# Attention and experts on eight cores: expert rows turned by TensorE, six p buffers, spread fillers, another front

### Which function is being tuned?

```python
xn = layernorm(x)
q, k, v = split(xn @ w_qkv.T)                  # 16 heads of 64
att = softmax(causal(q @ k.T / 8)) @ v @ w_out.T
logits = xn @ wr + br
vals, idx = top_k(logits, 2); gates = softmax(vals)
y_e = gelu(xn @ w1[e] + b1[e]) @ w2[e] + b2[e] # 4 experts, hidden 4096
c_e = gelu(b1[e]) @ w2[e] + b2[e]
ffn = sum over the two chosen e of gate * (y_e - c_e + sum(c))
out = x + att + ffn
```

### What does the change do?

Six parts. (1) DMA transposes of expert rows go; TensorE turns each gathered tile against the identity into a PSUM tile, and VectorE copies it to `xg`. For the first expert they are fillers in attention; for the others they stand at fixed places of the step before. (2) p has six buffers; the two new ones lie in memory that changes owner during attention. (3) Fillers are paced over all 288 steps with due times, instead of pair by pair. (4) The inverse of the softmax sums is split in three pieces on ScalarE, put at different steps. (5) The logit of a tile is one VectorE instruction, not two halves, and one every third step; routing operations are cut smaller. (6) In the front, half of wv is loaded first, x from the third tile on waits for it, groups rotate over four PSUM banks rather than two, and b1 comes laid out and isn't turned.

```diff
+    p_mov = [[at(f"p{n}_{i}", [128, 1024], BF16, o + 2048 * i) for i in range(2)]
+             for n, o in enumerate((o_wv, o_cat + 28672, o_qk))]
+    def p_of(i):
+        if i % NP < 4:
+            return p_fix[i % NP]
+        return p_mov[sum(i >= m for m in P_MOVE)][i % NP - 4]
 def act_exp(a, i):
     a.wait_ge(s_qk, i + 1)
-    if i >= 4:
-        a.wait_ge(s_av, i - 3)
+    if i >= NP:
+        a.wait_ge(s_av, i - NP + 1)
...
+        want = max(0, int(round(total * min(1.0, cum / all_))) - pops, need(i + 7))
+        if i >= 2 and is_first(i - 2):
+            n_a[j], _ = pull(min(2, want))
+        n_b[j], end = pull(want - n_a[j] if i >= 2 and is_last(i - 2) else (want - n_a[j]) // 2)
+        n_c[j], end = pull(want - n_a[j] - n_b[j])
...
+    def turned(f, e_, u, hc):
+        at_ = {(0, 7): 0, (0, 8): 1, (0, 9): 2, (0, 12): 3, (0, 13): 4, (0, 14): 5, (1, 2): 6, (1, 3): 7, (1, 4): 8}
+        t = at_.get((u, hc), 9)
+        return t if e_ < NE - 1 and t < (9 if f else 8) else None
-    def sp_expert_rows(s, f, e_):
-        for t in range(9 if f else 8):
-            m = rows_before(f, e_) + t
-            s.wait_ge(s_gb[m % 3], 16 * (m // 3 + 1))
-            sp_rows(s, e_, t, xstB[m % 3]).then_inc(s_xt[m % 3], 16)
 def pool_expert_rows(g, st, e_, ts):
     for t in ts:
         m = rows_before(st.half, e_) + t
         if m >= 3:
-            g.wait_ge(s_xt[m % 3], 16 * (m // 3))
+            g.wait_ge(s_tr, m - 2)
         pool_gather(g, st.tile_q(e_, t), xstB[m % 3], s_gb[m % 3])
+    def pe_turn(t, st, e_, tile, step):
+        f = st.half
+        m = rows_before(f, e_) + tile
+        t.wait_ge(s_gb[m % 3], 16 * (m // 3 + 1))
+        if m >= 2:
+            t.wait_ge(s_xe, m - 1)
...
+        for dc in range(NDC):
+            i = t.matmul(PY[m % 2][:, dc * 128:(dc + 1) * 128], xstB[m % 3][:, dc * 128:(dc + 1) * 128],
+                         identb[:], start=True, stop=True)
+        i.then_inc(s_tr)
 def pe_ffn(t, st):
...
             for hc in range(16):
+                tile = turned(f, e_, u, hc)
+                if tile is not None:
+                    pe_turn(t, st, e_ + 1, tile, step)
                 b = hc // 4
...
+    def dve_turned(v, f, e_, tile):
+        m = rows_before(f, e_) + tile
+        v.wait_ge(s_tr, m + 1)
+        v.tensor_copy(bass.AP(xg[e_ % 2], tile * 128, [[8 * XS, 128], [XS, 8], [1, 128]]),
+                      PY[m % 2].rearrange("p (c t) -> p c t", t=128)).then_inc(s_xe)
...
 def pool_prog(g):
-    g.memset(ident[:], 1.0)
+    g.dma_start(wv[0][:, 0:2048], wv_h.ap()[0, :, 0:2048]).then_inc(s_wva, 16)
+    g.dma_start(wv[0][:, 2048:4096], wv_h.ap()[0, :, 2048:4096]).then_inc(s_wv[0], 16)
...
-            if i == 7 * PER_PAIR:
-                g.wait_ge(s_g, PLACE[("q", 7, 3)] + 1)
+            if i == kq_done(7)[0]:
+                g.wait_ge(s_g, kq_done(7)[1] + 1)
                 for b in range(4):
                     pool_w1(g, 0, b)
```

More of the change, by code:

```diff
@@ L53 @@
 LAST_N = np.cumsum([is_last(i) for i in range(N_ST)]).tolist()
[L56 to L72, removed]
+LOG_PIECES = [(ts, k) for ts in range(NTS) for k in range(NE)]
+ROUTE = ("logits", "max", "cmp", "mask", "gate", "gate2", "gate3")
+LATE = ("cum", "slot", "slot2", "high", "low", "scr", "B0", "B1", "B2", "B3", "B4",
+        "A0a", "A0b", "A1a", "A1b", "A2a", "A2b", "A3a", "A3b")
+N_LOG = 3 * len(LOG_PIECES) - 2
+STEP_LATE = N_LOG + 11
+NP = 6
+P_MOVE = (198, 252)
+I_GATHER = 234
 def tile_groups():
@@ L84, in tile_groups @@
     n_front = len(order)
-    size = {"k": 8, "q": 8, "v": 8, "o": 8, "rank": 1, "list": 16}
-    todo, done, at = [], set(order), [0]
+    size = {"k": 8, "q": 8, "v": 8, "o": 8, "rank": 1, "list": 16, "x": 4}
+    due, free = {}, {}
+    for hp in range(1, NPAIR):
+        for tt in range(4):
+            due[("k", hp, tt)] = PER_PAIR * hp + tt * (2 * tt + 1) + 2 * tt
+            due[("q", hp, tt)] = PER_PAIR * hp + tt * (2 * tt + 1)
+            free[("k", hp, tt)] = free[("q", hp, tt)] = PER_PAIR * (hp - 1) - 2
+    for ts in range(NTS):
+        n = ts // 2
+        due[("v", 1, ts)] = 4 * PER_PAIR + n * (n + 1) // 2 + n + 4
+        free[("v", 1, ts)] = 0
+    todo = sorted(due, key=lambda g: (due[g], g[0], g[2]))
+    total = 8 * len(todo) + 72
+    all_ = sum(step_cost(k) for k in range(N_ST))
+    done, at, soon, now = {}, [None, 0], [], [0]
     n_qk, n_a, n_b, n_c = [[0] * (N_ST // 2 + 1) for _ in range(4)]
@@ L91, in pull @@
         got, end = 0, False
[L92 to L95, removed]
+        while n > 0 and not end:
+            if at[0] is None:
+                if soon:
+                    g = soon.pop(0)
+                else:
+                    ready = [x for x in todo if free[x] <= now[0]]
+                    if not ready:
+                        break
+                    g = ready[0]
+                    todo.remove(g)
+                at[0], at[1] = g, 0
+                order.append(g)
+            at[1] += 1
@@ L96, in pull, with need @@
             n, got = n - 1, got + 1
-            if at[0] == size[todo[0][0]]:
-                done.add(todo.pop(0))
-                at[0] = 0
+            if at[1] == size[at[0][0]]:
+                done[at[0]] = now[0]
+                at[0] = None
                 end = True
         return got, end
[L103 to L109, removed]
+    def need(step):
+        late = [g for g in todo if due[g] <= step]
+        left = size[at[0][0]] - at[1] if at[0] else 0
+        return 8 * len(late) + left if late or at[0] and due.get(at[0], 999) <= step else 0
@@ L110, in tile_groups @@
+    pops, cum, n_list = 0, 0.0, 0
     for j in range(N_ST // 2 + 1):
         i = 2 * j
[L112 to L132, removed]
+        now[0] = i
+        while need(i + 3):
+            got, _ = pull(1)
+            n_qk[j] += got
+            pops += got
         cum += sum(step_cost(k) for k in (i, i + 1) if k < N_ST)
-        if j == (N_LOG + 4) // 2 + 1:
-            todo.insert(1 if todo and at[0] else 0, ("rank",))
+        if i == N_LOG + 6:
+            soon.append(("rank",))
@@ L136, in tile_groups @@
             pops -= 1
-        if 2 * j >= STEP_LATE + len(LATE) and n_list < NE:
-            todo.insert(1 if todo and at[0] else 0, ("list", n_list))
+        if i >= STEP_LATE + len(LATE) and n_list < NE:
+            soon.append(("list", n_list))
             n_list += 1
             pops -= 16
[L141 to L151, removed]
@@ L152, in tile_groups @@
-        pops += n_a[j] + n_b[j] + n_c[j]
[L153 to L160, removed]
+        for b in range(3):
+            if i == I_GATHER + 8 * b + 8:
+                soon += [("x", t, half) for t in range(3 * b, 3 * b + 3) for half in range(2)]
+                pops -= 24
@@ new lines, in tile_groups @@
+        for k in (i - 8, i - 7):
+            if k >= 7 * PER_PAIR and is_last(k) and STEPS[k][1] % 2 == 1:
+                q = STEPS[k][1] // 2
+                for ts in range(4 * q, 4 * q + 4):
+                    for half in range(2):
+                        todo.append(("o", ts, half))
+                        due[todo[-1]], free[todo[-1]] = 999, 0
+        want = max(0, int(round(total * min(1.0, cum / all_))) - pops, need(i + 7))
+        if i >= 2 and is_first(i - 2):
+            n_a[j], _ = pull(min(2, want))
@@ L161, in tile_groups @@
+        n_b[j], end = pull(want - n_a[j] if i >= 2 and is_last(i - 2) else (want - n_a[j]) // 2)
+        n_c[j], end = pull(want - n_a[j] - n_b[j])
+        pops += n_a[j] + n_b[j] + n_c[j]
     n_loop = len(order)
     todo += [("o", ts, half) for ts in range(NTS) for half in range(2)
-             if ("o", ts, half) not in done and ("o", ts, half) not in todo]
-    while todo:
+             if ("o", ts, half) not in done and ("o", ts, half) not in todo and ("o", ts, half) != at[0]]
+    for g in todo:
+        free[g] = 0
@@ L165, in tile_groups, with kq_done @@
+    while todo or at[0]:
         pull(1)
-    return order, size, n_front, n_loop, n_qk, n_a, n_b, n_c
-ORDER, SIZE, N_FRONT, N_LOOP, N_QK, N_A, N_B, N_C = tile_groups()
+    return order, size, n_front, n_loop, n_qk, n_a, n_b, n_c, done
+ORDER, SIZE, N_FRONT, N_LOOP, N_QK, N_A, N_B, N_C, DONE_AT = tile_groups()
 PLACE = {g: n for n, g in enumerate(ORDER)}
-BANK = {g: (n + 1) % 2 if n < N_FRONT else 0 if n < N_LOOP else (2, 3, 4, 0)[(n - N_LOOP) % 4]
+def kq_done(hp):
+    gs = [(x, hp, tt) for x in "kq" for tt in range(4)]
+    return max(DONE_AT.get(g, -2) for g in gs) + 2, max(PLACE[g] for g in gs)
@@ L382, in build_nc @@
     s_xy, s_y0 = sem("x_in_y"), [sem(f"y0_{b}") for b in range(4)]
-    s_ga, s_xg, s_xz = [sem(f"gathA{t}") for t in range(3)], sem("xgA_made"), sem("xg_zeroed")
-    s_gb, s_xt = [sem(f"gathB{t}") for t in range(3)], [sem(f"xgB_made{t}") for t in range(3)]
+    s_ga, s_xz = [sem(f"gathA{t}") for t in range(3)], sem("xg_zeroed")
+    s_gb, s_tr, s_xe = [sem(f"gathB{t}") for t in range(3)], sem("rows_transposed"), sem("rows_evicted")
```

(213 more changed lines are left out.)

75 lines of the change are left out of this document (31 added, 44 removed).

### What does the profiler show before the change?

The page is one execution under the profiler, slowest core; times in us unless marked ns, Lnnn a source line. Parts: engine busy times, 40 slices in busy tenths (PEclk is TensorE's granted clock), DMA queues, the critical chain, the costliest instruction groups (busy, mean ns, idle before and its releaser), DMA issues.

```text
span 1566.3 us, 24076 instructions; the slowest of 8 cores (1563.3 to 1566.3 us)
## 1 busy us (share of the span) xinstructions
PE 1413.3 (90%) x8795; PEld 764.8 (49%) x8904; DVE 455.7 (29%) x756; ACT 609.1 (39%) x845; POOL 325.7 (21%) x303
## 2 busy tenths in 40 slices
PE   4888888867777899999999999999999999999993
PEld 2444444434444445545645645645645645645641
DVE  4566676665232220010041010041010041010041
ACT  3467777765778734303303302302402402402400
POOL 4112122110232322200044010044010043000042
PEclk9999999987999999999999999999999999999997
DMA  9821111043054969996889996889996889925177
GB/s 258 217 79 41 44 53 42 5 132 95 15 110 77 138 100 154 153 119 93 107 148 149 156 143 90 108 136 151 157 152 85 112 136 151 157 34 83 26 111 120
DMA packets 112775, 173.72 MB, mean 111 GB/s; under 512 B 42632, under 2 KB 75528, under 8 KB 111888
## 3 DMA queue, kind: packets, MB, share of 16 engines
q0 software_dynamic: 67760, 131.09, 56.2%
q1 hardware_dynamic: 44896, 41.01, 11.7%
HBM read 191.96 MB, written 54.54 MB: 157 GB/s over the span
## 4 chain that ended last, share of the span: by engine, by line
PE 82%; issue 4%; ACT 4%; DVE 3%; DMA 2%; DVEq 1%; POOL 1%; ACTq 0%; SPq 0%; POOLq 0%
PE SC L865 28%; PE SC L839 15%; PE PF L750 9%; PE PC L839 8%; PE PF L839 8%; PE PC L803 6%; PE SC L778 3%; ACT p L940 3%; PE SC L861 2%; PE SC L750 2%; PE PC L750 2%; DVE nb L1178 1%; DMA xt<-x 1%; DMA xstA<-xn_tm,idx_sb 1%; DVEq L1019 1%
## 5 line engine op out<-in xcount | busy, mean ns | idle before, releaser
L865 PE MATMUL SC<-w2b,h_sb 128*128 128x512 bf16 x2000 | 439.5, 379 | 3.4 <-issue 1.3
L940 ACT ACTIVATE p<-SC,cneg 128x1024 bf16<-128x1024 f32 (+1 forms) x288 | 296.3, 1063 | 124.4 <-PE PC L803 120.9
L865 PEld LDWEIGHTS SC<-w2b,h_sb 128*128 128x128 bf16 x2048 | 199.7, 98 | 243.0 <-issue 3.3
L967 ACT ACTIVATE h_sb<-SC,b_sb 128x364 bf16<-128x364 f32 (+1 forms) x192 | 108.0, 563 | 539.0 <-PE SC L839 539.0
L839 PE MATMUL SC<-xg,w1b 128*128 128x364 bf16 (+1 forms) x1536 | 251.6, 317 | 0.0
L803 PE MATMUL PC<-p,v_sb 128*128 128x256 bf16 (+1 forms) x1152 | 165.8, 272 | 31.3 <-DVE nb L1178 30.7
L839 PEld LDWEIGHTS SC<-xg,w1b 128*128 128x128 bf16 x1536 | 149.9, 98 | 87.0
L803 PEld LDWEIGHTS PC<-p,v_sb 128*128 128x128 bf16 x1152 | 111.2, 99 | 104.1 <-issue 53.3
L750 PE MATMUL PF<-xn_fm,wp 128*128 128x512 bf16 x445 | 131.7, 391 | 22.9 <-issue 9.3
L778 PE MATMUL SC<-q,k 64*128 64x256 bf16 (+1 forms) x1152 | 98.3, 271 | 40.8 <-ACT p L940 39.3
L839 PE MATMUL PF<-xg,w1b 128*128 128x364 bf16 (+1 forms) x768 | 133.7, 317 | 0.0
(11 more groups left out here) (159 smaller groups left out, 990.0 us busy)
## 6 DMA issues: line engine op xcount, KB each, us to landing
w1b<-w POOLq DMA_DIRECT2D x32, 1024.0 KB, 16.9
w2b<-w POOLq DMA_DIRECT2D x32, 1024.0 KB, 23.8
xt<-x SPq DMA_DIRECT2D x16, 512.0 KB, 22.3
xl<-x SPq DMA_DIRECT2D x16, 512.0 KB, 3.3
y<-x SPq DMA_DIRECT2D x16, 512.0 KB, 4.8
y<-xr POOLq DMA_DIRECT2D x16, 512.0 KB, 11.1
wp<-wqk POOLq DMA_DIRECT2D x8, 512.0 KB, 5.2
xn_tm<-xnb POOLq DMA_DIRECT2D x16, 256.0 KB, 9.1
```

The costliest lines, as they stand in the source:

```text
L865: m = t.matmul(pt[:, half * 512:(half + 1) * 512], h_sb[:, hc * CAP + tt * 128:hc * CAP + (tt + 1) * 128], w, start=(hc == 0), stop=(hc == ...
L940: a.activation(p_sb[i % 4][:].rearrange("p (h c) -> p h c", h=2)[:, :, 0:n], SC[i % 3][:].rearrange("p (h c) -> p h c", h=2)[:, :, 0:n], A ...
L967: a.activation(h_sb[:, hc * CAP + st.at[k]:hc * CAP + st.at[k] + st.chunks[k]], PH[i % 4][:, 0:st.chunks[k]], AF.Gelu, bias=b1_sb[:, col:c ...
```

### How long did it take before?

| what | before |
|---|---|
| time, median of 3 runs | 1567.86 us (1567.49 to 1571.85) |
| the profiled execution's own time; span of the profiled core | 1567.85 us; 1566.3 us |
| spans of the eight cores | 1563.3 to 1566.3 us |
| TensorE busy, whole span | 1413.3 us, 90% |
| ScalarE, VectorE, GpSimd busy | 609.1, 455.7, 325.7 us |
| TensorE busy 80 to 600 us (sum of seven stretches) | 421.2 of 520 us |
| TensorE busy 800 to 1500 us | 99.6% in each stretch |
| first matmul of the front that follows x, by the chain | 21.1 us |
| eight 128-column matmuls that turn a row tile in the front | 0.85 us |
| TensorE's waits, 120 to 620 us: scores on exp; values on the copy of the sums | 37.0 us (53 times); 28.3 us (30 times) |
| TensorE's idle time from 1500 us on | 23.8 of 66 us |

### What happened to the run time?

Run time went up by 4.2%.

The changed kernel takes 1636.58 us against 1567.67 us: ratio 1.0421, 95% interval 1.0386 to 1.0455. It is slower by 69 us; 39 had been forecast, and the time lies above the range. The profiled execution took 1637.48 us; its slowest core spans 1635.9 us, where before one spanned 1566.3.

A forecast was written before the change was run, and what follows sets the result against it. Uneven feeding of TensorE was taken to limit attention; the expert stage had no idle TensorE to give. Terms -59 - 10 - 6 + 8 + 23 + 83 = +39 us gave 1607 us, 8 in 10 between 1562 and 1632.

The forecast's parts named there:

- Waits at the turns: Expert stage: TensorE stalls 23 + 29 + 31 = 83 us at first turns due before their gathers land.
- 27 turns: Expert stage: 27 more row tiles turned by TensorE at 0.85 us each cost 23 us.
- The forecast's price of 0.85 us: Cost of one turn of eight 128-column matmuls, taken from the front, applied to nine and 27 turns.
- Attention and front: Before the experts: idle time -59, half-clock stretch -10, front -6, nine turns +8 us.
- idle time 99 to 40: Attention, 80 to 600 us: six p buffers and evenly spread fillers cut TensorE's idle time by 59 us.
- the half-clock stretch: Attention: the stretch where TensorE runs at a lower clock goes, saving 10 us.
- 6 forecast: Front of the kernel: the change saves 6 us there.
- Nine turns of the first expert: Attention: nine row tiles turned by TensorE cost +8 us at 0.85 us each.
- The forecast's faster case: Attention gives back nearly all 99 idle us, front 15, gathers land 25 us sooner: about 1490 us; 1550 with computed stalls.

### Why the direction was right and the time too low

The main cause of the 69 us is that TensorE, which works in order, stands still in front of turns whose gathered rows have not landed: three waits, 73.9 us in sum (63.4 to 74.5 us on the eight cores). With the expert stage's rows turned by DMA again and all else kept, the kernel took 1547.25 us, and that stage its old 943.2 us. With all turns kept but moved behind the landings, and the gathers moved with them, it took 1561.23 us, with 1.1 us of such waits.

Point by point:

- **Waits at the turns, forecast 83 us: measured 73.9.** The step was right: it compared the time at which the turn is due in TensorE's order (26 us into the step) with the time at which the first DMA transpose, which needs the same data, started in the old trace. What had been SyncE's idle time, which cost nothing, became TensorE's. Moving only the first three gathers of the later two of these steps ahead of the w2 loads gave back 8 us (1628.86 us), since the wait passed on to the fourth tile: it belongs to the backlog of the queue, not to one transfer. The first of the three waits has another origin, an addition to y (33.04 us) that had to land before the gather was issued.
- **27 turns, forecast 23 us: measured 12.** A turn of eight 128-column matmuls takes 0.44 to 0.45 us from its start to the next work, 12.2 us for 27. With the turns moved behind the landings the stage took 956.7 us, 13.5 more than 943.2, of which 1.1 was a wait. The Trainium skill (VectorE: DVE Perf Modes, section "The three transpose paths") gives 390 ns for one 128x128 transpose on TensorE and 1309 ns by DMA. Here eight in a row took TensorE 0.45 us, so the 390 ns doesn't hold for a stream, and which path is quicker by itself decided nothing: the slower one ran beside TensorE for free. The forecast's price of 0.85 us was read in the front of the kernel before, from a turn (25.37 to 26.22) soon after a wait of 7.68 us. TensorE ran slow there: eight 512-column matmuls took 3.57 us, later in the front 1.89 (the granted clock from 20 to 24 us reads 1.00 and doesn't show it). Later turns of that front take 0.44 us (40.89 to 41.33):

```profile
21.14 1.01 PE L764 MATMUL SC<-identb,xnb 128*128 128x128 bf16 x8 [7.68 <-DVE xnb L1288]
22.00 3.57 PE L750 MATMUL PC<-wv,xn_fm 128*128 128x512 bf16 x8
25.37 1.06 PE L764 MATMUL SC<-identb,xnb 128*128 128x128 bf16 x8
26.22 2.34 PE L750 MATMUL PF<-wv,xn_fm 128*128 128x512 bf16 x8
...
40.89 0.61 PE L764 MATMUL SC<-identb,xnb 128*128 128x128 bf16 x8
41.33 1.89 PE L750 MATMUL PF<-wv,xn_fm 128*128 128x512 bf16 x8
```

- **Not forecast: the clock behind a wait, some 6 us.** The stage grew by 92.2 us, 73.9 + 12.2 + 6.1; on the eight cores its growth less the waits is 17.4 to 19.0 us. The first eight w1 matmuls after the wait that ended at 893.85 us took 2.54 us instead of 1.40, and the granted clock over the stretch from 866 to 894 us is 0.63 on average, so for most of it at the lower of its two levels (1.2 and 2.4 GHz). The slow turns and matmuls right behind the three waits add up to 5.7 us of the 6.1.
- **Attention and front, forecast -67 us (idle time 99 to 40, the half-clock stretch, the front, less nine turns): measured -19.5.** This step failed, and it is why the time lies above the range: six p buffers and evenly spread fillers were to take 59 us of idle time out of the loop, and it fell by 25.5 us (98.7 to 73.2). The loop's busy time fell by 2.0 us and the front by 0.6 (4 us in the mean of the eight cores, of 6 forecast), while 8.6 us came back as output projection work after the loop, which I had not counted. The slow-clock stretch, forecast -10, moved: from 300 to 400 us the clock rose from 0.88 to 0.97, from 400 to 500 us it fell from 0.98 to 0.91.
- **What the runs show in place of that step.** I had read ScalarE's 120.9 us of waiting for p buffers as what starves TensorE. With four buffers in place of six, and the expert stage's rows turned by DMA in both, the kernel took 1558.24 against 1547.25 us: the buffers are worth some 10 us. Exp's idle time changed little (109.8 to 103.7 us in the mean of the eight cores); its releaser did, from the values to the scores. TensorE's waits on exp went from 39.3 us to 0.9, of which all but some 6 us was gone with four buffers already, but its waits on VectorE's copies out of the one filler bank (k, q and v) rose to 33.1 us; k and q alone had cost 7.7 us before. Both p buffer counts have these waits; that they are what now bounds the loop is read from the waits and wasn't tested by a run.
- **Nine turns of the first expert, forecast +8 us:** doing them by DMA again, with the expert stage's rows by DMA too, changed nothing that can be measured (1545.78 against 1547.25 us). That they filled idle time of the loop fits this; it isn't shown apart.
- **Balance over the profiled spans:** -19.5 + 73.9 + 12.2 + 6.1 - 3.1 (tail) = +69.6 us.
- **The forecast's faster case, 1550 us with the stalls as computed:** its own terms don't give that. With all 99 us of idle time back they are -99 - 10 - 15 + 8 + 23 + 83 = -10 us, so 1558 us at the least.

What stays open: which of the pacing, the split inverse, the longer logit pieces, the new front and the changed order of VectorE's work made the rest of attention's gain; none was run alone.

### What carries over to other kernels?

Before work is moved from an idle queue onto an engine that works in order, look up in the old trace when its input landed and compare that with the place it gets in the order: a late arrival that cost nothing on a side queue costs its full lateness on the main engine. If it is late, move the consumer behind the landing, with its transfers if need be; moving a few transfers ahead only hands the wait to the next one behind the same backlog. A large wait row isn't a price: take the wait away in thought and ask what the engine would wait for next. And read a unit price from a stretch that runs as the new place will, not from one right after a wait.

### What did the hardware show that was not expected?

- A turn of eight 128x128 bf16 tiles cost TensorE 0.44 to 0.45 us between full-speed matmuls, half of the 0.85 us that the front's first turns took after a wait.
- 27 DMA transposes in the expert stage cost TensorE nothing: 943.2 us with them, and TensorE busy in all of it.
- After waits of 19.6 to 28.3 us, the next eight matmuls of 364 columns took 2.46 to 2.63 us instead of 1.40; after the first wait the eight behind them took 2.62 us as well. Full speed was back within 6 us of each wait's end.
